# Local attention inside a segment recurrence: 64-column score blocks, one exponential per head, and a memory chain by pairs of heads

## The edit

The two 64-row halves of the score bank now hold only their own 64 x 64 blocks, in 256 columns. VectorE adds the mask while it takes them out of PSUM, reduces the maximum, and subtracts it; ScalarE does one exponential over the 256 columns; VectorE sums, inverts, and spreads the inverse over two columns, one of which is zero on each half; GpSimd's multiplication writes the 128 x 128 blocks with their zeros. The next head's scores wait for the mask addition and no longer for the exponential. The memory's read, delta, write and update are issued, and signalled, by pairs of heads.

```diff
 # GpSimd
-                nc.gpsimd.tensor_tensor(p[:, :, :], p[:, :, :], prec[:, :].unsqueeze(2).broadcast_to([P, NPAIR, P]), ALU.mult).then_inc(pn_ready, 1)
+                nc.gpsimd.tensor_tensor(pr[:, :, :].rearrange("p a (i c) -> p a i c", i=2), near[:, :, :].unsqueeze(2).broadcast_to([P, NPAIR, 2, SEG]),
+                                        prec[:, :, :].unsqueeze(3).broadcast_to([P, NPAIR, 2, SEG]), ALU.mult).then_inc(pn_ready, 1)
 # TensorE
-                    pe.wait_ge(p_ready, m.upto(GH, h))
-                nc.tensor.matmul(ps[:, 6, :].rearrange("p (a c) -> p a c", a=NPAIR), ident_b[:, :],
-                                 mask_b[:, :].unsqueeze(1).broadcast_to([P, NPAIR, P]), start=True, stop=False, skip_group_check=True)
+                    pe.wait_ge(sc_taken, m.upto(GH, h))
                 for s in range(NSEG):
                     seg = slice(s * SEG, (s + 1) * SEG)
-                    last = nc.tensor.matmul(ps[khalf(s), 6, seg], qT[:, seg], kT[:, seg],
-                                            start=False, stop=(s >= NSEG - 2), skip_group_check=True)
+                    at_pair = slice(s // 2 * SEG, s // 2 * SEG + SEG)
+                    last = nc.tensor.matmul(ps[khalf(s), 6, at_pair], qT[:, seg], kT[:, seg], start=True, stop=True)
...
-                pe.wait_ge(delta_ready, n.upto(NUPD, s + 1))
-                if s or not n.first:
-                    pe.wait_ge(read_done, n.upto(NREAD, s))
-                for h in range(GH):
-                    last = nc.tensor.matmul(region(0, WB)[:, h, :], kn[n.par][:, h, s // 2, :], delta[s % 2][:, h, :], start=True, stop=True)
-                last.then_inc(u_ready, 1)
+                for p in range(2):
+                    pe.wait_ge(delta_ready, n.upto(2 * NUPD, 2 * s + p + 1))
+                    if s or not n.first:
+                        pe.wait_ge(read_done, n.upto(2 * NREAD, 2 * (s - 1) + p + 1 if s else 0))
+                    for h in (2 * p, 2 * p + 1):
+                        last = nc.tensor.matmul(region(0, WB)[:, h, :], kn[n.par][:, h, s // 2, :], delta[s % 2][:, h, :], start=True, stop=True)
+                    last.then_inc(u_ready, 1)
 # ScalarE (and take_read by pairs, in the same way)
-                for p in range(NPAIR):
-                    last = nc.scalar.activation(pr[:, p, :], ps[:, 6, p * P:(p + 1) * P], ACT.Exp,
-                                                bias=negm[:, p:p + 1], scale=float(DK) ** -0.5, accum_out=psum_[:, p:p + 1])
-                last.then_inc(p_ready, 1)
+                nc.scalar.activation(near[:, :, :], near[:, :, :], ACT.Exp, scale=float(DK) ** -0.5).then_inc(p_ready, 1)
 # VectorE
-                nc.vector.tensor_reduce(negm[:, :], ps[:, 6, :].rearrange("p (a c) -> p a c", a=NPAIR), AXX, ALU.max, negate=True).then_inc(max_raw, 1)
+                if h or not m.first:
+                    dve.wait_ge(pn_ready, m.upto(GH, h))
+                nc.vector.tensor_tensor(near[:, :, :], ps[:, 6, 0:NPAIR * SEG].rearrange("p (a c) -> p a c", a=NPAIR),
+                                        mask[:, :].unsqueeze(1).broadcast_to([P, NPAIR, SEG]), ALU.add).then_inc(sc_taken, 1)
+                dve.wait_ge(sc_taken, m.upto(GH, h + 1))
+                nc.vector.tensor_reduce(rowmax[:, :], near[:, :, :], AXX, ALU.max).then_inc(max_raw, 1)
                 dve.wait_ge(max_raw, m.upto(GH, h + 1))
-                nc.vector.tensor_scalar(negm[:, :], negm[:, :], float(DK) ** -0.5, None, ALU.mult).then_inc(max_ready, 1)
+                nc.vector.tensor_tensor(near[:, :, :], near[:, :, :], rowmax[:, :].unsqueeze(2).broadcast_to([P, NPAIR, SEG]), ALU.subtract).then_inc(max_ready, 1)
 
             def inv_sum(m, h):
                 dve.wait_ge(p_ready, m.upto(GH, h + 1))
-                nc.vector.reciprocal(prec[:, :], psum_[:, :]).then_inc(rs_ready, 1)
+                nc.vector.tensor_reduce(psum_[:, :], near[:, :, :], AXX, ALU.add).then_inc(sum_ready, 1)
+                dve.wait_ge(sum_ready, m.upto(2 * GH, 2 * h + 1))
+                nc.vector.reciprocal(psum_[:, :], psum_[:, :]).then_inc(sum_ready, 1)
+                dve.wait_ge(sum_ready, m.upto(2 * GH, 2 * h + 2))
+                nc.vector.tensor_tensor(prec[:, :, :], psum_[:, :].unsqueeze(2).broadcast_to([P, NPAIR, 2]), own[:, :].unsqueeze(1).broadcast_to([P, NPAIR, 2]),
+                                        ALU.mult).then_inc(rs_ready, 1)
...
+                for p in range(2):
+                    hs = slice(2 * p, 2 * p + 2)
...
+                    nc.vector.reciprocal(rd[:, hs], region(DK, WB)[:, hs, 0]).then_inc(rd_ready, 1)
...
+                    nc.vector.tensor_tensor(delta[s % 2][half, hs, 0:DK], region(0, DK, half)[:, hs, :], rd[half, hs].unsqueeze(2).broadcast_to([SEG, 2, DK]),
+                                            ALU.mult).then_inc(tmp_ready, 1)
+                    dve.wait_ge(tmp_ready, n.upto(2 * (NUPD - 1), 2 * (s - 1) + p + 1))
+                    nc.vector.tensor_tensor(delta[s % 2][half, hs, 0:DK], v[n.par][half, s // 2, hs, :], delta[s % 2][half, hs, 0:DK],
+                                            ALU.subtract).then_inc(delta_ready, 1)
...
+                for p in range(2):
+                    hs = slice(2 * p, 2 * p + 2)
+                    dve.wait_ge(u_ready, n.upto(2 * NUPD, 2 * s + p + 1))
+                    dve.wait_ge(mem_ready, n.upto(2 * NSEG, 2 * s + p + 1))
+                    nc.vector.tensor_tensor(mem[:, hs, :], region(0, WB)[:, hs, :], mem[:, hs, :], ALU.add).then_inc(mem_ready, 1)
```

More of the change, by code:

```diff
@@ L1207, in recur_layer1 @@
         se = t.sb("m_se", [P, NGRP * GH])
-        ident_b = t.sb("m_ident_b", [P, P], BF16)
-        mask_b = t.sb("m_mask_b", [P, P], BF16)
+        mask = t.sb("m_mask", [P, SEG])
+        own = t.sb("m_own", [P, 2])
         xT = [t.sb(f"m_xT{n}", [P, 2, KC, S], F32R) for n in range(PAR)]
@@ L1220, in recur_layer1 @@
         at = [t.sb(f"m_at{n}", [P, GH, S]) for n in range(NAT)]
+        near = t.sb("m_near", [P, NPAIR, SEG])
         pr = t.sb("m_pr", [P, NPAIR, P])
         prT = t.sb("m_prT", [P, S])
-        negm, psum_, prec = t.sb("m_negm", [P, NPAIR]), t.sb("m_psum", [P, NPAIR]), t.sb("m_prec", [P, NPAIR])
+        rowmax, psum_, prec = t.sb("m_rowmax", [P, NPAIR]), t.sb("m_psum", [P, NPAIR]), t.sb("m_prec", [P, NPAIR, 2])
         mem = t.sb("m_mem", [P, GH, WB])
@@ L1248, in recur_layer1 @@
             t.sem(n) for n in ("sc_ready", "max_raw", "max_ready", "p_ready", "rs_ready", "pn_ready"))
+        sc_taken, sum_ready = t.sem("sc_taken"), t.sem("sum_ready")
         pt_psum, pt_ready, bt_psum, bt_ready = (t.sem(n) for n in ("pt_psum", "pt_ready", "bt_psum", "bt_ready"))
@@ L1390, in normalise @@
                 pool.wait_ge(rs_ready, m.upto(GH, h + 1))
-                p = pr
-                nc.gpsimd.tensor_tensor(p[:, :, :], p[:, :, :], prec[:, :].unsqueeze(2).broadcast_to([P, NPAIR, P]), ALU.mult).then_inc(pn_ready, 1)
+                nc.gpsimd.tensor_tensor(pr[:, :, :].rearrange("p a (i c) -> p a i c", i=2), near[:, :, :].unsqueeze(2).broadcast_to([P, NPAIR, 2, SEG]),
+                                        prec[:, :, :].unsqueeze(3).broadcast_to([P, NPAIR, 2, SEG]), ALU.mult).then_inc(pn_ready, 1)
             PIECES = [slice(i * P, (i + 1) * P) for i in range(NBLK * HID // P)]
@@ L1533, in read_memory @@
                     pe.wait_ge(sigk_placed, n.upto(GH, GH))
-                pe.wait_ge(mem_ready, n.upto(NSEG, s + 1))
-                for h in range(GH):
-                    last = nc.tensor.matmul(region(0, WB)[:, h, :], sg[n.par][h][:, s // 2, 2 * (s % 2):2 * (s % 2) + 2, :].rearrange("p a c -> p (a c)"),
-                                            mem[:, h, :], start=True, stop=True)
-                last.then_inc(d_ready, 1)
+                for p in range(2):
+                    pe.wait_ge(mem_ready, n.upto(2 * NSEG, 2 * s + p + 1))
+                    for h in (2 * p, 2 * p + 1):
+                        last = nc.tensor.matmul(region(0, WB)[:, h, :], sg[n.par][h][:, s // 2, 2 * (s % 2):2 * (s % 2) + 2, :].rearrange("p a c -> p (a c)"),
+                                                mem[:, h, :], start=True, stop=True)
+                    last.then_inc(d_ready, 1)
             def write_memory(n, s):
@@ L1542, in write_memory @@
                     pe.wait_ge(kn_ready, n.upto(GH, GH))
-                pe.wait_ge(delta_ready, n.upto(NUPD, s + 1))
-                if s or not n.first:
-                    pe.wait_ge(read_done, n.upto(NREAD, s))
-                for h in range(GH):
-                    last = nc.tensor.matmul(region(0, WB)[:, h, :], kn[n.par][:, h, s // 2, :], delta[s % 2][:, h, :], start=True, stop=True)
-                last.then_inc(u_ready, 1)
+                for p in range(2):
+                    pe.wait_ge(delta_ready, n.upto(2 * NUPD, 2 * s + p + 1))
+                    if s or not n.first:
+                        pe.wait_ge(read_done, n.upto(2 * NREAD, 2 * (s - 1) + p + 1 if s else 0))
```

(63 more changed lines are left out.)

## The program it belongs to

```python
def step(carry, seg):
    mem, z = carry
    qq, kk, vv = seg
    sigma_q = elu(qq) + 1.0
    scores = einsum('bhsk,bhtk->bhst', qq, kk) / scale
    scores = where(causal_mask, scores, -inf)          # within the segment
    att_dot = softmax(scores, axis=-1) @ vv
    att_mem = sigma_q @ mem / (sigma_q @ z)
    sigma_k = elu(kk) + 1.0
    delta = vv - sigma_k @ mem / (sigma_k @ z)
    mem_new = mem + einsum('bhsk,bhsv->bhkv', sigma_k, delta)
    z_new = z + sigma_k.sum(axis=-2)
    att = beta * att_mem + (1.0 - beta) * att_dot
    out = att.reshape(Bsz, SEG, H * DV) @ Wo
    return (mem_new, z_new), out
```

## The kernel as it stood

| | |
|---|---|
| median of three runs | 3092.78 us (3088.75 to 3093.85) |
| profiled execution | 3093.47 us, span 3091.7 us |
| busy over the span | PE 84%, DVE 59%, ACT 55%, POOL 30% |
| from 1340 to 1600 us (spline windows) | PE 223.93 of 260 us, DVE 166.07, ACT 146.15, granted clock 0.93 |
| from 2000 to 2500 us | PE 478.36 of 500 us, DVE 285.70, ACT 298.66, POOL 78.05, granted clock 1.00 |
| last operation of the chain | PE, in the recurrence |

### Its profile

One profiled execution on the slowest core, in us unless ns is written; L12 is line 12 of the kernel. 1 busy time (PEld: TensorE's weight loads), 2 busy tenths in 40 slices (PEclk: granted clock), 3 DMA queues, 4 the chain that ended last, 5 costly groups with the idle time before them and its releaser, 6 DMA issues.

```text
span 3091.7 us, 49695 instructions
## 1 busy us (share of the span) xinstructions
PE 2609.9 (84%) x17764; PEld 1897.7 (61%) x17764; DVE 1835.6 (59%) x5143; ACT 1700.2 (55%) x3749; POOL 928.4 (30%) x1147
## 2 busy tenths in 40 slices
PE   5888599999997344488888899999999999999996
PEld 2444233443333333367777788888888888888886
DVE  2222677777774398666666655555555555565553
ACT  2434377777776122355555566565665656665562
POOL 3666255422212465124433431111111111111110
PEclk9998699999999666699999999999999999999998
DMA  2444466543431643411111210011101011100100
GB/s 81 144 150 124 138 183 192 180 124 110 109 108 30 215 164 130 146 33 37 62 52 39 79 60 24 20 38 54 44 21 37 22 37 62 36 22 21 39 8 9
DMA packets 137536, 246.13 MB, mean 80 GB/s; under 512 B 23504, under 2 KB 96720, under 8 KB 132176
## 3 DMA queue, kind: packets, MB, share of 16 engines
q1 hardware_dynamic: 123344, 215.18, 21.6%
q0 software_dynamic: 13952, 27.82, 3.0%
HBM read 158.42 MB, written 84.49 MB: 79 GB/s over the span
## 4 chain that ended last, share of the span: by engine, by line
PE 38%; ACT 12%; DVE 6%; issue 2%; DMA 0%; POOL 0%; SPq 0%; POOLq 0%; DVEq 0%
PE ps L1547 8%; PE ps L1564 7%; PE ps L1472 7%; PE ps L1526 5%; ACT m_pr L1659 3%; PE ps L1536 3%; PE ps L1507 3%; ACT m_am L1676 3%; PE ps L1458 2%; ACT m_at L1669 2%; PE ps L1554 2%; ACT m_kn L1654 2%; DVE m_delta L1787 2%; DVE m_delta L1785 1%; PE ps L1517 1%
## 5 line engine op out<-in xcount | busy, mean ns | idle before, releaser
L786 DVE CUSTOM_DVE_ANT_0 a_masked<-ps,a_behind 128x128 bf16<-128x128 f32 (+3 forms) x1024 | 446.8, 488 | 139.3 <-PE ps L672 137.6
L1472 PE MATMUL ps<-m_xT,m_wqk 128*128 128x512 f32 x1536 | 422.5, 411 | 10.7 <-DVE m_mask_b L1903 10.7
L758 ACT ACTIVATE a_p<-ps 128x1024 f32<-128x1024 f32 (+2 forms) x384 | 338.2, 882 | 149.0 <-PE ps L697 147.3
L1392 POOL TENSOR_TENSOR m_pr<-m_pr,m_prec 128x512 f32<-128x512 f32 x128 | 133.3, 1042 | 864.1 <-DVE m_prec L1764 864.1
L1792 DVE TENSOR_TENSOR m_mem<-ps,m_mem 128x516 f32<-128x516 f32 x224 | 155.8, 696 | 341.0 <-PE ps L1547 341.0
L1547 PE MATMUL ps<-m_delta,m_kn 128*128 128x129 f32 x1792 | 259.3, 289 | 95.0 <-DVE m_delta L1787 62.4
L1547 PEld LDWEIGHTS ps<-m_delta,m_kn 128*128 128x128 f32 x1792 | 231.4, 197 | 159.5 <-DVE m_delta L1787 147.9
L1676 ACT ACTIVATE m_am<-ps,m_rd 64x128 f32<-64x128 f32 x896 | 252.2, 356 | 132.0 <-DVE m_rd L1781 129.6
L1472 PEld LDWEIGHTS ps<-m_xT,m_wqk 128*128 128x128 f32 x1536 | 271.5, 190 | 58.2 <-DVE m_mask_b L1903 11.0
L672 PE MATMUL ps<-a_k,a_q 96*128 96x128 bf16 (+3 forms) x1024 | 232.7, 309 | 85.9 <-DVE a_rowmax L786 46.8
L1669 ACT ACTIVATE m_at<-ps,m_share 128x512 f32<-128x512 f32 x128 | 88.0, 687 | 326.6 <-PE ps L1526 326.6
(11 more groups left out here) (249 smaller groups left out, 5026.5 us busy)
## 6 DMA issues: line engine op xcount, KB each, us to landing
m_xT<-xt_dram SPq DMA_DIRECT2D x32, 1024.0 KB, 4.8
parts<-p_part SPq DMA_DIRECT2D x192, 128.0 KB
a_q<-parts SPq DMA_DIRECT2D x64, 192.0 KB
a_k<-parts SPq DMA_DIRECT2D x64, 192.0 KB
values<-p_v SPq DMA_DIRECT2D x16, 544.0 KB, 4.7
a_v<-values SPq DMA_DIRECT2D x64, 136.0 KB
outs<-a_o POOLq DMA_DIRECT2D x256, 34.0 KB
a_q<-parts SPq DMA_DIRECT2D x64, 128.0 KB
```

The source lines that it names most:

```text
L758: nc.scalar.activation(pt[u % 2][:, h0:h0 + n, START[k]:START[k + 1]], src, ACT.Exp, scale=float(HD) ** -0.5).then_inc(exp_done, 1)
L786: last = nc.vector.tensor_tensor_reduce(masked[:, to:to + wide], ps[:, 4 + at % 2, h * wide:(h + 1) * wide], behind[:, S - wide:S], 1.0, - ...
L1472: last = nc.tensor.matmul(ps[:, bank, :], weights, x, start=(c == 0 and n == 0), stop=(c == KC - 1 and n == 2))
```

## Expected

After the spline windows TensorE, busy 478.36 of 500 us, was taken as the bound. Per window, 1.8 us gained less 1.5 us returned left 0.3 us, some 10 us and a little more: 3079 us, range 3045 to 3112.

## Measured

Change in run time: -1.5%.

The changed kernel takes 3045.92 us (median of 5, 3044.24 to 3046.76) against 3092.78 us of before beside it: a ratio of 0.9845, 95% interval 0.9834 to 0.9855. It is 46.9 us faster, where about 14 us were forecast, and lies at the lower edge of the range given (3045 to 3112 us).

A forecast was written before the change was run, and what follows sets the result against it.

The forecast's parts named there:

- The mask product: On TensorE's chain, removing the product that adds the mask saves 0.21 us per head, 0.84 us per window.
- The wait for the copy: Most of the write product's wait for ScalarE's memory copy should go: 32.4 us of the stage, 1.0 us per window.
- The reason for that gain: On ScalarE, one exponential of about 0.4 us replaces four taking 1.40 us of the chain and holding back the memory copy.
- The return in the third segment: Longer VectorE work before GpSimd's normalising delays the transposes: about 1.3 us of new wait there.
- The sum: Per window, 1.8 us gained less 1.5 us of new waits leaves 0.3 us, some 10 us in all.
- The fear for the spline windows: In eight spline windows VectorE paces; eight more microseconds of its work each, partly reaching the end, give 3115 us; slower 0.26.

## Review

### Why the prediction had the direction and not the size

**The main cause.** The kernel became 46.9 us faster mainly by what changed in the local scores. With the scores changed alone it took 3028.8 us against 3094.2 us, 65 us less. With the memory chain split by pairs alone it took 3066.5 us, 28 us less. Both together took 3045.9 us: the pairs on top of the scores cost about 17 us (13 us between the two traces). In the whole change 26 to 27.5 us of the saving are the product of the identity with the mask, which TensorE no longer makes, for the changed kernel with as many columns put back took 3073.4 us. What else is gained is a wait of TensorE for ScalarE's copy of the memory, 1.42 us in an ordinary window, whose idle time either part removes, and 10.6 us in the last window, which the pairs shorten; a new wait for GpSimd, 0.88 us in an ordinary window, takes some of it back.

**The mask product: right.** The forecast was 0.84 us saved per window of four heads. With the product put back a window went from 51.83 to 52.70 us.

**The wait for the copy: right in kind, too small.** The forecast took the idle time before the write product (the one that adds to the memory), 1.0 us per window, as the gain. Each of the two waits was 0.47 us of idle time, and the eight passes of the product behind it took 1.13 us instead of the 0.89 us that they take when they follow other products. Both went away, which is (0.47 + 0.24) x 2 = 1.42 us. The page "TensorE: Matmul & The Clock Gate" of the Trainium skill (Step-by-step: what each phase is for) says that the drain of a product is hidden only behind the next one; the 0.89 us in a stream and the 1.13 us after a wait agree with it in kind.

**The reason for that gain: half right.** The forecast gave it to the single exponential, which took 0.42 us where four had taken 1.40 us of the chain. With the pairs and the old four exponentials the idle time was gone as well, but the eight passes still took 1.15 us in these places; with the scores alone they took 0.89 us. With four exponentials of 64 columns put into the changed kernel a window took 51.85 us instead of 51.83 us. So either part removes the idle time, and the two gains do not add; the restart remained where the pairs stood alone.

**The return in the third segment: right in kind, too large.** The forecast expected a new wait of the transposes of the probabilities for GpSimd, 1.3 us in the third segment, because the sum now has three operations of VectorE (0.40, 0.18 and 0.17 us) where one reciprocal stood, and because the pairs add work there. The trace shows 0.77 us of idle time and 0.11 us of restart (0.66 instead of 0.55 us for the four transposes). In the two later segments the forecast said 0.1 us each; the transposes took 0.55 instead of 0.44 us there. The page "VectorE: DVE Perf Modes" of the Trainium skill (The TRN2 errata — SBUF-src ops pay a fixed extra latency per instruction) says that operations of VectorE that read SBUF run slower than specified by a fixed cost per instruction, not by a factor. That there is a fixed cost, this case agrees: the subtraction in delta, both of whose operands lie in SBUF, took 689 ns for 512 columns and 422 ns for 256 (medians), so about 155 ns are left at zero columns.

**The sum: the step that failed.** The forecast subtracted 1.5 us of new waits from 1.8 us of gains in each of 32 windows, and the 0.3 us that was left carried the errors of both. Two of its terms were mis-sized by about 0.4 us each, both the same way: the copy's wait gave back 1.42 us and not 1.0 us, since the restart behind it was not counted, and the new waits took 0.88 + 0.22 = 1.10 us and not 1.5 us. By the chains of waits an ordinary window gave 0.86 us (mask), 1.42 us (copy) and 0.27 us (a write product in the fourth segment that no longer waits for delta, 0.89 instead of 1.16 us), and took back 0.88 us, 0.22 us, and 0.24 us where delta of the second pair ends later. That leaves 1.21 us, and the windows shortened from 53.05 to 51.83 us. Over 23 of them it is 28.4 us. The forecast's sum was some 10 us for all 32; besides the 28.4 us, six windows with spline work gave 7.9 us and the last one 10.6 us.

**The last window: left out.** The forecast priced all 32 windows alike, so here it put 0.3 us where 10.6 us came. The last one has nothing to project, so the chain of read, delta, write and update stands bare, and there the split by pairs pays: 50.67 us became 40.07 us in the whole change, 37.67 us with the pairs alone, and 50.22 us with the scores alone. TensorE's granted clock was 0.76 in that window before and 0.91 after, 1.00 with the pairs alone. An estimate for the share of the clock: in the window before, seven groups of eight passes took 2.10 us at the lower level, where the same groups took 1.16 us at the upper one, which makes 7 x 0.94 = 6.6 us. The changed kernel lost some too, about 2.4 us, the 40.07 us less the 37.67 us at a clock of 1.00. That leaves about 4 us to the clock, and the other 6 us would be the overlap. No run separates the two. After that window the changed kernel loses 1.6 us again (13.62 instead of 12.00 us), at a clock of 0.88; with the mask product put back the same stretch ran at 1.00 and took 12.00 us.

**The fear for the spline windows: not borne out.** The forecast feared 3115 us, because VectorE paces the windows with spline work and gets more to do. In six of them VectorE's work rose from 234.0 to 288.8 us, and they still went from 368.2 to 360.3 us. TensorE idled a little longer there: the wait for the copy (8.0 us) went and the wait for delta fell from 30.2 to 27.2 us, while 14.2 us of waiting for GpSimd came. What fell was its busy time, from 325.0 to 313.6 us. Some 5 us of that are the mask product (24 heads at 0.21 us). The rest would be restarts and the clock: the granted clock was 0.95 in these windows before and 0.98 after, 0.99 with the scores alone and 0.94 with the pairs alone. The burden of VectorE did show, though, in what the pairs took there: with the scores alone the six windows took 349.1 us, with both parts 360.3 us.

What is not settled is how the six spline windows divide among their causes. In the changed kernel they vary by up to 1.6 us among themselves: two at a granted clock of 1.00 took 59.43 and 59.45 us, four at 0.97 took 59.46 to 61.02 us. No run shows what lowered the clock in some of them.

### What to carry to other kernels

Where two large terms nearly cancel, price each of them by the chain at that place, restarts included, before subtracting, because the idle time that a wait's row shows is not all that a removed wait gives back. Two parts of a change that remove the same wait do not add, and each may still bring its own cost: the split by pairs, which made alone shortens the bare chain of the last window by 13 us (a part of that by the clock, as estimated above), cost about 17 us on balance once the other part had removed the wait it was good for. A pipeline's last turn, where nothing fills the gaps, is a stage of its own and wants a line of its own in the sum.

### What the runs showed of the hardware that was not expected

In the last window, where TensorE waits for VectorE at every step, its granted clock depended on the kernel. Before, it stood at 0.50, the lower level, from 3047 to 3055 us, with TensorE busy for 5.50 of 8 us; from 3030 to 3039 us, ahead of the fall, it had stood at 1.00 with 6.00 of 9 us busy. In the changed kernel it stood at 1.00 from 3005 to 3011 us, with 4.65 of 6 us busy. Over the whole window it was 0.76 before, 0.80 with the scores alone, 0.91 with both parts and 1.00 with the pairs alone. The eight passes of a product that took 1.16 us at the upper level took 2.10 us at the lower one. So the split by pairs went along with a higher clock; that its shorter waits caused it is not shown.
